# The last tile's transpose and lo part ahead of the other tile's product, and its zero-point term by ScalarE and GpSimd

**Profile.** How to read it: one execution, slowest core, us unless ns; L and a number is a source line. 1 busy time by engine, 2 the same in 40 slices (tenths; PEclk the granted TensorE clock), 3 DMA queues, 4 the chain that set the end, 5 groups by cost and what they waited for, 6 DMA issues and landing times.

```text
span 262.5 us, 6355 instructions
## 1 busy us (share of the span) xinstructions
PE 251.3 (96%) x2288; PEld 210.7 (80%) x2288; DVE 227.7 (87%) x416; ACT 142.3 (54%) x237; POOL 181.8 (69%) x226
## 2 busy tenths in 40 slices
PE   6989999999989999999999999999999999999993
PEld 3867888898979897887897899888788887777683
DVE  2879888777989999998799789989999899887896
ACT  4477798635274455457352658663437475266340
POOL 3185899999997929899759697466378554563371
PEclk9999999999999999999999999999999999999999
DMA  6999940502752846466048236563535525110204
GB/s 192 314 369 387 384 118 2 120 0 62 172 130 61 181 133 164 114 145 122 2 112 201 54 109 141 124 159 86 146 100 126 124 61 123 42 42 4 81 0 160
DMA packets 29110, 33.93 MB, mean 129 GB/s; under 512 B 4056, under 2 KB 20632, under 8 KB 29080
## 3 DMA queue, kind: packets, MB, share of 16 engines
q1 hardware_dynamic: 29080, 33.54, 47.3%
HBM read 25.00 MB, written 8.39 MB: 127 GB/s over the span
## 4 chain that ended last, share of the span: by engine, by line
PE 74%; DVE 8%; POOL 7%; issue 4%; ACT 3%; DMA 2%; SPq 1%; DVEq 0%; POOLq 0%; ACTq 0%
PE psum L964 12%; PE psum L966 11%; PE psum L965 11%; PE psum L1143 9%; PE psum L1128 6%; PE psum L1106 5%; PE psum L1058 4%; PE psum L1059 4%; PE psum L1130 3%; PE psum L1104 2%; PE psum L988 2%; ACT E L776 2%; PE psum L1048 2%; DMA X<-L_attn_a_x 2%; POOL X L606 2%
## 5 line engine op out<-in xcount | busy, mean ns | idle before, releaser
L633 POOL TENSOR_SCALAR_AFFINE_SELECT E<-E 128x512 f32<-128x512 f32 x64 | 40.4, 656 | 36.4 <-ACT E L776 36.2
L776 ACT ACTIVATE E<-psum 128x1536 f32<-128x1536 f32 x32 | 46.3, 1448 | 30.6 <-PE psum L1143 16.3
L913 DVE TENSOR_REDUCE nmax<-psum 128x4 f32<-128x512 f32 (+1 forms) x64 | 59.4, 944 | 1.9 <-PE psum L1106 1.8
L964 PE MATMUL psum<-XT_lo,wb_hi 128*128 128x256 f32 x128 | 37.5, 293 | 0.9 <-DVE XT_lo L839 0.9
L965 PE MATMUL psum<-XT_hi,wb_lo 128*128 128x256 f32 x128 | 36.2, 282 | 0.0
L966 PE MATMUL psum<-XT_hi,wb_hi 128*128 128x256 f32 x128 | 36.1, 282 | 0.0
L964 PE MATMUL psum<-wb_lo,XT_hi 128*128 128x256 f32 (+1 forms) x96 | 32.6, 340 | 0.1
L640 ACT ACTIVATE parts<-SH 128x512 bf16<-128x512 f32 x32 | 19.9, 626 | 21.8 <-POOL SH L626 12.6
L966 PE MATMUL psum<-wb_hi,XT_hi 128*128 128x256 f32 (+1 forms) x96 | 30.6, 319 | 0.0
L965 PE MATMUL psum<-wb_hi,XT_lo 128*128 128x256 f32 (+1 forms) x96 | 30.6, 319 | 0.0
L1106 PE MATMUL psum<-QK 128*128 128x128 bf16 x256 | 28.9, 220 | 0.2 <-DVE nmax L913 0.2
(11 more groups left out here) (119 smaller groups left out, 667.7 us busy)
## 6 DMA issues: line engine op xcount, KB each, us to landing
qk_parts<-parts SPq DMA_DIRECT2D x16, 384.0 KB, 2.8
QK<-qk_parts SPq DMA_DIRECT2D x32, 192.0 KB
QK<-qk_parts SPq DMA_DIRECT2D x32, 128.0 KB
X<-L_attn_a_x SPq DMA_DIRECT2D x8, 256.0 KB, 5.9
QK<-qk_parts SPq DMA_DIRECT2D x32, 64.0 KB
out<-X SPq DMA_DIRECT2D x6, 256.0 KB, 2.2
wb_raw<-L_attn_b_wk SPq DMA_DIRECT2D x1, 1024.0 KB, 10.1
wb_raw<-L_attn_b_wv SPq DMA_DIRECT2D x1, 1024.0 KB, 11.8
```

The costliest lines, as they stand in the source:

```text
L633: last = nc.gpsimd.affine_select(out=e, in_=e, compare_op=ALU.is_ge, fill=0.0, base=0, pattern=[[0, GH], [1, P]], channel_multiplier=-1)
L776: nc.scalar.activation(E[:, n % 2], bank(3, 3), ACT.Exp, scale=float(HD) ** -0.5).then_inc(done[k], 1)
L913: nc.vector.tensor_reduce(nmax[:, u % 2, g::NG, t], (bank(1, 2) if t else bank(0)).rearrange("p (h k) -> p h k", h=GH), AX, ALU.max, negat ...
L964: nc.tensor.matmul(out_, stat[0], mov[1], start=first, stop=False)
```

**Starting point.**

- time, median of 3 runs: 264.29 us (263.94 to 264.35)
- time of the profiled execution: 264.26 us
- its span in the trace: 262.5 us
- mean granted TensorE clock: 0.998
- busy TensorE: 251.3 us (96%)
- busy VectorE: 227.7 us (87%)
- busy GpSimd: 181.8 us (69%)
- busy ScalarE: 142.3 us (54%)
- busy VectorE, 257 to 258 us / 258 to 259 us: 1.00 / 0.96 us

**Reference program.**

```python
def _L0_ffn_ref(input, qweight, scale, zero, bias):
    weight = (w_int.astype(scale.dtype) - zero) * scale      # w_int: [OC, IC] nibbles
    return jnp.einsum('bsi,oi->bso', input, weight) + bias
x = x + _L0_attn_a_ref(_layernorm(x, axis=-1), ...)
x = x + _L0_ffn_ref(_layernorm(x, axis=-1), ...)
x = x + _L0_attn_b_ref(_layernorm(x, axis=-1), ...)
x = x + _L0_ffn_ref(_layernorm(x, axis=-1), ...)
```

**Patch.** In `PLAN` the last tile's `NO` and `T` stand ahead of the other tile's first product half, its `TH` ahead of tile `(4, 2, 1)`'s eviction, and its `TL` ahead of the other tile's first eviction half. The last tile's `FS` is gone. In its place `FG` on ScalarE writes row sum times `shift_r` into a new buffer `shifted`, and `FP` on GpSimd adds that buffer to `X`; the last tile's `FD` waits for `FP`.

```diff
-    ("TL", 4, 3, 0), ("F", 4, 3, 0, 0), ("RW", 4, 3, 0), ("FS", 4, 3, 0), ("RS", 4, 3, 1), ("FD", 4, 2, 1),
-    ("NO", 4, 3, 1), ("RW", 4, 3, 1), ("FD", 4, 3, 0, 0), ("OS", 3, 0, 0), ("OS", 1, 1), ("T", 4, 3, 1), ("OS", 2, 1),
-    ("TH", 4, 3, 1), ("TL", 4, 3, 1), ("F", 4, 3, 0, 1), ("F", 4, 3, 1, 0), ("F", 4, 3, 1, 1), ("BA", 4, 3, 1),
-    ("FS", 4, 3, 1), ("FD", 4, 3, 0, 1), ("OS", 3, 0, 1), ("FD", 4, 3, 1, 0), ("OS", 3, 1, 0), ("FD", 4, 3, 1, 1),
-    ("OS", 3, 1, 1),
+    ("TL", 4, 3, 0), ("NO", 4, 3, 1), ("T", 4, 3, 1), ("F", 4, 3, 0, 0), ("RW", 4, 3, 0), ("FS", 4, 3, 0),
+    ("RS", 4, 3, 1), ("TH", 4, 3, 1), ("FD", 4, 2, 1), ("RW", 4, 3, 1), ("TL", 4, 3, 1), ("FD", 4, 3, 0, 0),
+    ("OS", 3, 0, 0), ("OS", 1, 1), ("OS", 2, 1), ("F", 4, 3, 0, 1), ("F", 4, 3, 1, 0), ("F", 4, 3, 1, 1),
+    ("BA", 4, 3, 1), ("FG", 4, 3, 1), ("FP", 4, 3, 1), ("FD", 4, 3, 0, 1), ("OS", 3, 0, 1), ("FD", 4, 3, 1, 0),
+    ("OS", 3, 1, 0), ("FD", 4, 3, 1, 1), ("OS", 3, 1, 1),
...
+SHIFTED_BY_POOL = (4, B - 1, NT - 1)
...
+        shifted = sb("shifted", [P, C], F32)
...
+                elif k == "FP":
+                    s, b, t = st[1:]
+                    pool.wait_ge(done["FG"], 1)
+                    pool.wait_ge(done["BA"], upto("BA", s, b, t))
+                    nc.gpsimd.tensor_tensor(X[:, b, t], X[:, b, t], shifted[:], ALU.add).then_inc(done[k], 1)
...
+                elif k == "FG":
+                    s, b, t = st[1:]
+                    act.wait_ge(done["DS"], 1)
+                    act.wait_ge(done["RW"], upto("RW", s, b, t))
+                    nc.scalar.activation(shifted[:], shift_r[:], ACT.Identity,
+                                         scale=row_sum[:, s // 2 - 1, b, t:t + 1]).then_inc(done[k], 1)
...
-                    dve.wait_ge(done["FS"], upto("FS", s, b, t))
+                    if (s, b, t) == SHIFTED_BY_POOL:
+                        dve.wait_ge(done["FP"], 1)
+                    else:
+                        dve.wait_ge(done["FS"], upto("FS", s, b, t))
```

**Effect.** New time over old: 0.997, so close to no change.

The changed kernel takes 263.51 us (median of 22 runs, 262.99 to 264.59) against 264.26 us before (median of 22, 263.77 to 265.43). The ratio is 0.997 with a 95% interval of 0.9961 to 0.9979, which is 0.55 to 1.03 us saved. The profiled execution took 263.82 us, with a span of 262.1 us at a granted clock of 1.00.

A forecast was written before the change was run, and what follows sets the result against it. The prediction took VectorE to set the time at the kernel's end. Taking the zero-point term off it (0.66 us), less 0.05 us for a store queue, gave 263.7 us, range 263.25 to 264.15.

The forecast's parts named there:

- VectorE's list sets the end: At the kernel's end VectorE's instructions follow without a gap from 255.59 us to the last add's end at 260.36 us.
- TensorE has by then long finished each half that VectorE evicts: In the final evictions, TensorE's product halves end long before VectorE needs them, except its wait for the last tile's lo part.
- The move alone brings nothing: On VectorE the lo part and the other tile's first eviction half change places; their sum stays 0.86 + 0.60 us.
- the other half of the change counts: The last tile's zero-point term leaves VectorE, 0.66 us from start to next start; the last add ends near 259.70 us.
- The slack of the new path: GpSimd's second add ends near 258.0 us; the third eviction's add wants it at about 258.4 us, 0.4 us of slack.
- GpSimd and VectorE in the same buffers: At the last evictions GpSimd's add takes over 2.4 us, evictions wait, time is 264.8 us; chance of slower 0.06.
- The stores: The other tile's stores start 0.6 us later, perhaps leaving a small queue before the last store; 0.05 us off the gain.

**Why the prediction was right in its time, and where a step was off.**

All stretches below run from the last tile's residual add on VectorE (251.47 us in the kernel before, 251.67 us in the changed one), to leave out what differed earlier. The ends of matmuls are modelled by the profile. Two rows of the kernel before, the last matmul of the last half's product and the eviction of that half:

```profile
258.99 0.28 PE L1059 MATMUL psum<-wf,XT_hi 128*128 128x256 f32 x1
259.43 0.48 DVE L880 SCALAR_TENSOR_TENSOR psum<-psum,offset,scale_r 128x256 f32<-128x256 f32 x1
```

The same two in the changed kernel:

```profile
258.39 0.28 PE L1075 MATMUL psum<-wf,XT_hi 128*128 128x256 f32 x1
258.96 0.48 DVE L893 SCALAR_TENSOR_TENSOR psum<-psum,offset,scale_r 128x256 f32<-128x256 f32 x1
```

- **The time.** 263.7 us was forecast, in a range of 263.25 to 264.15, and faster by over 0.2% held the best chance. Measured were 263.51 us against 264.26 us, ratio 0.997 (0.9961 to 0.9979). Against the 264.29 us known then, the forecast was a saving of 0.59 us; the tail gave 0.60 us.
- **The main cause.** Two limits ended almost together in the kernel before, VectorE's list of work and TensorE's product of the last tile, and the change moves both. It takes the last tile's zero-point term (0.66 us) from VectorE, and by the new order the last tile's product starts 0.86 us earlier. With both parts, the stretch to the last add's end fell from 8.89 to 8.23 us. With the new order alone, the term still on VectorE, it stayed at 8.89 us (264.56 us against 264.33 us); with the term given to ScalarE and GpSimd in the old order it was 8.90 us (264.65 us against 264.33 us). Neither part showed a gain without the other.
- **VectorE's list sets the end.** This step held, in size too, with the product out of the way: VectorE's zero-point instruction took 0.66 us from its start to the next start, and the stretch, like VectorE's busy time in it, shrank by 0.66 us.
- **"TensorE has by then long finished each half that VectorE evicts".** This step failed. In the kernel before, the last half's product ended at 259.27 us and its eviction began at 259.43 us, only 0.16 us later. The modelled end of a matmul was there to be read, and I looked at VectorE's gapless row alone. With the term's move alone VectorE waited 0.50 us for the product's third half, and both last evictions began 0.10 us after the ends of their products; so of the 0.16 us only about 0.06 us was free, an estimate from these rows. In the changed kernel the product ends at 258.67 us, 0.29 us ahead of its last eviction.
- **"The move alone brings nothing", but "the other half of the change counts".** The first statement, on the new order by itself, was right by the run with the order alone. The second gave the whole 0.66 us to taking the term off VectorE; by itself that lengthened the stretch by 0.01 us. That the new order starts the product about 0.9 us earlier and keeps TensorE out of the way was in the text; that the gain hung on it was not. The sum came out because the change held both parts.
- **The slack of the new path.** The term, now made by ScalarE and added by GpSimd, was to be ready 0.4 us before VectorE's first eviction add of that tile; measured were 0.30 us. The second add on GpSimd began 0.14 us after the bias add had ended, where I had put one right behind the other. The ScalarE product took 0.73 us, against my 0.7 us. It did not follow the copy before it, as I had said, but waited 0.23 us for GpSimd's row sum; that its end, at 256.46 us in a tail that began 0.20 us later, fits the forecast 256.3 us is luck, as the copy had ended earlier than I assumed.
- **GpSimd and VectorE in the same buffers.** That the two would disturb each other was my strongest way to a slower kernel, and it did not come. GpSimd's added add took 1.28 us beside VectorE's evictions, and with the term left out altogether VectorE's halves kept their 0.48 and 0.42 us and their pace of 0.86 us. The Trainium skill, "SBUF — State Buffer", section "Who interferes with whom", says that a VectorE instruction with at most one input in SBUF, outside its two-port modes, does not contend with GpSimd. Each instruction of these evictions reads one 128x256 operand from `psum` and one from SBUF (the first of the two also one factor per row), and the trace agrees: 0.48 and 0.42 us with GpSimd's add beside them and without it.
- **The stores.** I took 0.05 us off for a queue before the last store. With the spans to the thousandth, from the last add to the end it was 2.19 us after and 2.14 us before. With two older stores issued early it was 2.12 us, and with the queue full but the term left out 2.18 us. So the sign and the size fit, from one profiled execution each.
- **What is left.** The tail gives 0.60 us of the measured 0.75 us. The interval, 0.55 to 1.03 us, includes the 0.60 us, so the other 0.15 us are not clear of noise and are not attributed; the stretch ahead of the tail, in which both kernels do the same steps, was 0.20 us longer in the profile of the changed kernel.

**What to carry to other kernels.**

Where an engine's row shows no gap, look at how far ahead its supplier is before you price work taken off it: here TensorE's product ended 0.16 us ahead of the last eviction, and the 0.66 us taken off VectorE alone became a wait. Two limits that end together have to be moved together, and a run of each part alone tells this at once. Work off the critical engine can be longer than what it replaces: GpSimd's add and ScalarE's product take 1.28 + 0.73 us for the 0.74 us of VectorE. They cost VectorE no time here: they end 0.30 us before they are needed, and with the term left out altogether the stretch was 8.23 us as well.

**What the runs showed of the hardware.**

An element-wise add of 128x512 float32 took 1.28 us on GpSimd, 1.9 times the 0.69 us of VectorE's eviction add of the same size. The Trainium skill, "GPSIMD Engine Reference", section "Elementwise — side-by-side cycle accounting", gives a ratio of 1.96 for a two-input float32 add of 2048 elements; the trace comes near it with 512, though VectorE read one of its operands from `psum`.

I had expected a small queue of stores, and it was close to full: in the changed kernel the DMA engines were busy almost without a pause from about 258.7 to 261.2 us (share 1.04 between 260.5 and 261.0 us). Still the last 128 KB landed in 1.8 us instead of 1.7 us, and in the kernel without the term, with the same share, in 1.7 us.
